# The second join of a blocked triangular inverse as 64x64 tiles, with shorter norms and split substitution steps

**Trace summary.** One profiled execution on the slowest core, in us unless ns is written; L12 is line 12 of the kernel. 1 busy time (PEld: TensorE's weight loads), 2 busy tenths in 40 slices (PEclk: granted clock), 3 DMA queues, 4 the chain that ended last, 5 costly groups with the idle time before them and its releaser, 6 DMA issues.

```text
span 151.9 us, 3290 instructions; the slowest of 8 cores (150.7 to 151.9 us)
## 1 busy us (share of the span) xinstructions
PE 138.2 (91%) x1092; PEld 121.7 (80%) x1092; DVE 123.4 (81%) x321; ACT 114.8 (76%) x342; POOL 73.6 (48%) x119
## 2 busy tenths in 40 slices
PE   7889998897999999999579999999989999998980
PEld 7779785696898888843179999999989999887970
DVE  0637998899889899999999799998389795797653
ACT  3133899999885569999899999899968755514661
POOL 7733999869986999999940650610030000000000
PEclk9999999999999999999965999999999999999999
DMA  5780842643104445451039850000044000000000
GB/s 112 247 290 12 263 154 70 211 140 94 44 4 138 145 152 167 134 170 69 0 88 321 227 201 0 4 0 0 0 142 140 0 6 0 0 0 0 4 0 35
DMA packets 3888, 14.38 MB, mean 95 GB/s; under 512 B 416, under 2 KB 928, under 8 KB 3488
## 3 DMA queue, kind: packets, MB, share of 16 engines
q1 hardware_dynamic: 3872, 14.17, 29.9%
HBM read 14.04 MB, written 0.13 MB: 93 GB/s over the span
## 4 chain that ended last, share of the span: by engine, by line
PE 52%; DVE 29%; ACT 10%; issue 4%; DMA 2%; DVEq 0%; ACTq 0%
PE work L615 12%; PE pair L615 11%; DVE pair L1124 7%; DVE prod L1120 7%; PE proj L615 6%; PE proj L793 5%; PE proj L581 4%; DVE Lneg L1250 3%; PE work L633 3%; DMA x_sb<-in_x 2%; PE work L822 2%; ACT chan_k L875 2%; PE work L688 2%; ACT Lneg L970 2%; DVE chan_k L349 2%
## 5 line engine op out<-in xcount | busy, mean ns | idle before, releaser
L581 PE MATMUL proj<-yo,w_raw 128*128 128x256 f32 (+1 forms) x192 | 37.8, 347 | 1.5 <-DVE chan_k L349 1.4
L581 PEld LDWEIGHTS proj<-yo,w_raw 128*128 128x128 f32 x192 | 31.4, 190 | 6.1 <-DVE chan_k L349 2.4
L349 DVE SCALAR_TENSOR_TENSOR chan_v<-raw_v,small,chan_v 128x255 f32<-128x255 f32 (+2 forms) x48 | 20.4, 495 | 0.1
L349 DVE SCALAR_TENSOR_TENSOR chan_k<-proj,small,chan_k 128x255 f32<-128x255 f32 (+2 forms) x48 | 19.0, 472 | 1.2 <-ACT chan_k L875 1.1
L444 POOL TENSOR_TENSOR chan_q<-chan_q,shifted 128x256 f32<-128x256 f32 x24 | 17.5, 728 | 1.9
L467 POOL TENSOR_TENSOR chan_q<-chan_q,eg 128x512 f32<-128x512 f32 x4 | 5.6, 1394 | 26.0 <-PE pair L633 12.6
L439 POOL TENSOR_TENSOR shifted<-raw_q,small 128x256 f32<-128x256 f32 x24 | 14.7, 613 | 0.0
L1124 DVE TENSOR_TENSOR pair<-prod,pair 128x31 f32<-128x31 f32 (+15 forms) x31 | 10.7, 346 | 1.1
L1120 DVE TENSOR_TENSOR prod<-lb,pair 128x31 f32<-128x31 f32 (+15 forms) x31 | 10.5, 338 | 1.1
L875 ACT ACTIVATE chan_k<-proj,small 128x256 f32<-128x256 f32 x16 | 6.6, 474 | 3.6 <-PE proj L581 3.6
L581 PE MATMUL proj<-w_raw,yo 128*128 128x512 f32 x16 | 7.6, 605 | 1.2 <-ACT zs L1020 1.1
(11 more groups left out here) (283 smaller groups left out, 391.7 us busy)
## 6 DMA issues: line engine op xcount, KB each, us to landing
w_raw<-in_w_pieces SPq DMA_DIRECT2D x16, 512.0 KB, 4.1
ffn_raw<-in_w_ffn SPq DMA_DIRECT2D x3, 1024.0 KB, 11.2
w_o<-in_w_out SPq DMA_DIRECT2D x4, 512.0 KB, 5.2
x_sb<-in_x SPq DMA_DIRECT2D x1, 256.0 KB, 3.5
small<-in_small SPq DMA_DIRECT2D x1, 144.5 KB, 3.3
out<-x_sb SPq DMA_DIRECT2D x1, 128.0 KB, 2.0
```

The costliest lines, as they stand in the source:

```text
L349: engine.scalar_tensor_tensor(out=acc, in0=src, scalar=w_conv[:, s, h, TAPS - 1 - back:TAPS - back], in1=acc, op0=ALU.mult, op1=ALU.add).t ...
L581: ins = pe.matmul(ps, a, b, start=(i == 0), stop=(i == len(terms) - 1))
```

**Starting point.**

| what | value |
|---|---|
| time, median of 3 runs | 153.76 us (153.38 to 153.94) |
| the profiled execution, span of the slowest core | 151.9 us (cores 150.7 to 151.9) |
| TensorE matmuls busy | 138.2 us (91%), 1092 records |
| VectorE busy | 123.4 us (81%), 321 instructions |
| ScalarE busy | 114.8 us (76%), 342 instructions |
| GpSimd busy | 73.6 us (48%), 119 instructions |
| chain that ended last | PE 52%, DVE 29%, ACT 10%, issue 4%, DMA 2% |
| of it in the substitution | L1124 7%, L1120 7% |
| granted TensorE clock | 0.9 or more in all 40 slices but two (0.6 and 0.5), at 76 to 83.5 us |

**Reference program.**

```python
q, k = l2norm(q), l2norm(k)                 # x * rsqrt(sum(x*x) + 1e-6), per head
Tm = -einsum('bhnik,bhnjk->bhnij', k_beta, k) * decay        # strictly lower part
inv = solve_triangular(eye - Tm, eye, lower=True, unit_diagonal=True)
u, w = inv @ v_beta, inv @ (k_beta * exp(gc))
# scan over chunks: v_new = u - w @ S; out = q*exp(gc) @ S + attn @ v_new; S is updated
core = weight * out * rsqrt(mean(out*out) + 1e-6) * silu(z)
x = x + layernorm(core @ W_out)
x = x + layernorm((silu(xn @ wu.T) * (xn @ wg.T)) @ wd.T)      # ternary wu, wg, wd
```

**Modification.**

- Join level 1 reads only the 64 rows that hold data. Unit u writes its result to the half of the PSUM partitions that u % 2 names. `LM` reads rows 64 to 127 for every unit; `MY` reads rows and writes partitions of the same half. For this `X` is laid out in halves by unit, `Y1` becomes one tile of 4 groups with two units side by side, and the zero fill of their lower halves (`pad`) goes.
- The evictions of level 1: `LM` is one copy over 128 partitions, `MY` two copies of 64. The transposes `YX` and the copies `lift` become two each.
- Substitution steps with m(32 - m) of at least 100 elements are done as two halves of the rows: multiply, multiply, add, add. The first multiply of the next step waits only for the first add.
- Norms: the epsilons move into the bias of the logarithm, `knorm` has two operations in place of three, `ss` goes, and `negk` moves from the VectorE (in `kq`) to the GpSimd (in `kroot`).
- Join level 0 is unchanged.

```diff
     "vector": """
         xnT gate_ins gates gc proj.K.0 proj.K.1 proj.K.2 proj.K.3 proj.K.4 proj.K.5 proj.K.6 proj.K.7 knorm.0
         gram.0.0 gram.0.1 knorm.1 gram.1.0 gram.1.1 knorm.2 gram.2.0 gram.2.1 knorm.3 gram.3.0 gram.3.1 pack.3.1
-        pack.3.3 blocks sub.0.62 flip.1 flip.0 proj.V.0 proj.V.1 proj.V.2 YX.0.0 kq.0 kq.1 YX.0.1 proj.V.3
-        proj.V.4 proj.V.5 kq.2 YX.0.2 YX.0.3 proj.V.6 proj.V.7 ye.0 ye.1 kq.3 total kS.0 kS.1 ss.Q.0 ye.2 ss.Q.1
-        below.0 digits.0 fac.0 ye.3 fac.1 ss.Q.2 o.0 o.1 kS.2 kS.3 below.1 digits.1 fac.2 o.2 ss.Q.3 fac.3 o.3
+        pack.3.3 blocks sub.0.31 flip.1 flip.0 proj.V.0 proj.V.1 proj.V.2 YX.0.0 kq.0 kq.1 YX.0.1 proj.V.3
+        proj.V.4 proj.V.5 kq.2 YX.0.2 YX.0.3 proj.V.6 proj.V.7 ye.0 ye.1 kq.3 total kS.0 kS.1 ye.2
+        below.0 digits.0 fac.0 ye.3 fac.1 o.0 o.1 kS.2 kS.3 below.1 digits.1 fac.2 o.2 fac.3 o.3
         below.2 digits.2""",
     "gpsimd": """
-        clear fours rows.0 rows.1 rows.2 rows.3 preset masks.0 masks.1 masks.2 masks.3 consts pad proj.Q.0
+        clear fours rows.0 rows.1 rows.2 rows.3 preset masks.0 masks.1 masks.2 masks.3 consts proj.Q.0
         proj.Q.1 pack.0.0 pack.0.1 pack.0.2 pack.0.3 pack.1.0 pack.1.1 pack.1.2 pack.1.3 pack.2.0 pack.2.1
         pack.2.2 pack.2.3 pack.3.2 proj.Q.2 proj.Q.3 proj.Q.4 proj.Q.5 proj.Q.6 kroot.0 proj.Q.7 place.0 kp.0
...
@@ -322,6 +321,16 @@
 
         def chunks(s, g, par):
             return chan_q[:, heads(g), :] if s == Q else chan[s][:, heads(g), par * P:(par + 1) * P]
+
+        def half_of(side):
+
+            return slice(side * P // 2, (side + 1) * P // 2)
+
+        def lift(b, side):
+
+            at, to = slice(BLK * b, BLK * b + BLK), P // 2 * side + BLK * b
+            x_b = X[to:to + BLK].rearrange("p g (h i) c -> p (g h) i c", i=2)
+            return x_b[:, :, side, at], xm[at, 0].rearrange("p (m i) c -> p m i c", i=2)[:, :, side, :]
 
         def bank_of(step):
...
@@ -467,19 +476,23 @@
                 pool.tensor_tensor(q, q, eg[:, g], ALU.mult).then_inc(kp_ready, 1)
 
 
-            pool.memset(eps[:], LN_EPS).then_inc(consts_step, 1)
+            for i, value in enumerate((LN_EPS, L2_EPS, L2_EPS * DH * RMS_EPS)):
+                pool.memset(eps[:, i:i + 1], value).then_inc(consts_step, 1)
             pool.memset(upper[:], 1.0).then_inc(consts_step, 1)
-            pool.wait_ge(consts_step, 4)
+            pool.wait_ge(consts_step, 6)
             select(upper[:], 0, [[1, P]], -1, ALU.is_ge, 0.0)
...
@@ -511,14 +524,12 @@
                     pool.wait_ge(fours_step, 4)
                     pool.tensor_copy(chosen_rows[0:P // 2], of_four[0:P // 2].unsqueeze(2)
                                      .broadcast_to([P // 2, 2 * NG, P])).then_inc(fours_step, 1)
-                elif name == "pad":
-
-                    pool.memset(X[P // 2:], 0.0).then_inc(padded, 1)
-                    pool.memset(Y[1][P // 2:], 0.0).then_inc(padded, 1)
                 elif name == "preset":
                     pool.wait_ge(xn_ready, 1)
-                    pool.memset(Y[0][:], 0.0).then_inc(y_preset, 1)
-                    pool.memset(X[0:BLK, :, :, BLK:], 0.0).then_inc(y_preset, 1)
+                    pool.memset(Y0[:], 0.0).then_inc(y_preset, 1)
+                    for side in range(2):
+                        pool.wait_ge(y_preset, side + 1)
+                        pool.memset(X[P // 2 * side:P // 2 * side + BLK, :, :, BLK:], 0.0).then_inc(y_preset, 1)
                 elif name == "proj":
                     convolve(*step[1:])
                 elif name == "rows":
...
-                    pool.tensor_copy(X[at, :, :, at].rearrange("p g u c -> p (g u) c"), xm[at, 0]).then_inc(lifted[g], 1)
+                    for side in range(2):
+                        to, of = lift(g, side)
+                        pool.tensor_copy(to, of).then_inc(lifted[g], 1)
                 elif name == "kroot":
 
+                    two = slice(2 * g, 2 * g + 2)
+                    pool.wait_ge(gate_act, 6)
+                    pool.wait_ge(norm_step, N_NORM * (2 * g + 2))
+                    pool.tensor_tensor(negk[:, two], negc[:, two, 1], egc[:].rearrange("p (g h) -> p g h", h=HG)[:, two],
+                                       ALU.mult).then_inc(negk_ready, 1)
                     pool.wait_ge(rs_ready, g + 1)
                     for i in range(2 * g, 2 * g + 2):
                         pool.tensor_tensor(fk[:, i], rs[:, i], beta[:, :, heads(i)], ALU.mult).then_inc(fk_ready, 1)
...
-                elif name == "LM":
-
-                    pe.wait_ge(m_cleared, 1)
-                    pe.wait_ge(m_made[0], g + 1)
-                    pe.wait_ge(placed[2], 1)
-                    pe.wait_ge(placed[3], 1)
-                    each(step, lambda u: [(l_g[:, u, low], m_g[:, u, high])], P // 2, UG)
                 elif name == "MY" and lv == 0:
 
                     pe.wait_ge(y_made[0], g - g % 2 + 2)
                     pe.wait_ge(flipped, 2)
                     each(step, lambda u: [(xm[:, 0, UG * g + u, :], y_g[:, u, :])], P // 2, UG)
-                elif name == "MY":
-
-                    pe.wait_ge(padded, 2)
-                    pe.wait_ge(y_made[1], g + 1)
-                    pe.wait_ge(x_made[0], g + 1)
-                    pe.wait_ge(lifted[0], 1)
-                    pe.wait_ge(lifted[1], 1)
-                    each(step, lambda u: [(x_g[:, u, :], y_g[:, u, :])], P // 2, UG)
+                else:
+                    if name == "LM":
+                        pe.wait_ge(m_cleared, 1)
+                        pe.wait_ge(m_made[0], g + 1)
+                        pe.wait_ge(placed[2], 1)
+                        pe.wait_ge(placed[3], 1)
+                    else:
+                        pe.wait_ge(y_preset, 3)
+                        pe.wait_ge(y_made[1], ORDINAL["LM", 1, g])
+                        pe.wait_ge(x_made[0], g + 1)
+                        pe.wait_ge(lifted[0], 2)
+                        pe.wait_ge(lifted[1], 2)
+                    ps = bank(step)
+                    for u in range(UG):
+                        side = half_of(u % 2)
+                        dst = ps[side, u // 2 * (P // 2):(u // 2 + 1) * (P // 2)]
+                        if name == "LM":
+                            ins = pe.matmul(dst, Lneg[high, g, u, low], M[high, g, u, high], start=True, stop=True)
+                        else:
+                            ins = pe.matmul(dst, X[side, g, u, :], Y1[side, g, u // 2, :], start=True, stop=True)
+                    ins.then_inc(work_filled, 1)
 
             def idle_bank(at):
 
...
 
-            def inverse_root(x, log, y, log_done, done, count):
-
-                act.activation(log, x, ACT.Ln).then_inc(log_done, 1)
+            def inverse_root(x, log, y, log_done, done, count, bias, scale=1.0):
+
+                act.activation(log, x, ACT.Ln, bias=bias, scale=scale).then_inc(log_done, 1)
                 act.wait_ge(log_done, count)
                 act.activation(y, log, ACT.Exp, scale=-0.5).then_inc(done, 1)
 
...
-                    act.wait_ge(ss_read[K], 2 * g + 1 + 1)
+                    for a in range(2):
+                        act.wait_ge(k_summed[a], 2 * g + 2)
                     inverse_root(kss[:, two].rearrange("p g a h -> p (g a h)"), log_k[:, at],
-                                 rs[:, two].rearrange("p g a h -> p (g a h)"), log_k_done, rs_ready, g + 1)
+                                 rs[:, two].rearrange("p g a h -> p (g a h)"), log_k_done, rs_ready, g + 1,
+                                 eps[:, 1:2])
                 elif name == "fac":
 
                     act.wait_ge(rms_step, g + 1)
-                    inverse_root(rms[:, g], log_o[:, HG * g:HG * (g + 1)], fac[:, g], log_o_done, fac_ready, g + 1)
+                    inverse_root(rms[:, g], log_o[:, HG * g:HG * (g + 1)], fac[:, g], log_o_done, fac_ready, g + 1,
+                                 eps[:, 2:3], 1.0 / DH)
                 elif name == "pack":
                     pack(*step[1:])
                 elif name == "silu_set":
...
-                    act.activation(Y[1][0:P // 2, g % 2], by_unit(step)[0:P // 2], ACT.Copy).then_inc(y_made[1], 1)
+                    ps = filled(step).rearrange("p a b -> p (a b)")[:, 0:HG * P // 2]
+                    act.activation(Y1[:, g].rearrange("p m c -> p (m c)"), ps, ACT.Copy).then_inc(y_made[1], 1)
                 elif name == "MY" and step[1] == 0:
 
                     ps = by_unit(step)
@@ -1045,7 +1075,11 @@
                                    ACT.Copy).then_inc(m_made[0], 1)
                 elif name == "MY":
 
-                    act.activation(M[0:P // 2, g, :, P // 2:], by_unit(step)[0:P // 2], ACT.Copy).then_inc(m_made[1], 1)
+                    ps = filled(step).rearrange("p a b -> p (a b)")[:, 0:HG * P // 2]
+                    ps = ps.rearrange("p (m c) -> p m c", c=P // 2)
+                    m_g = M[0:P // 2, g].rearrange("p (m i) t -> p m i t", i=2)
```

(120 more changed lines are left out.)

1 line of the change is left out of this document (removed).

**Forecast.** No single engine was taken to bound the kernel: a serial VectorE substitution chain, then matmuls and ScalarE evictions side by side, both nearly full. Gains of 0.15 + 1 + 0.5, about 1.6 us, gave 152.1 us, range 150.4 to 153.7 us.

**Effect.** The kernel now needs 1.2% less time.

The kernel after takes 151.97 us (median of 4 runs, 151.66 to 152.33) against 153.63 us for the kernel before on the same chip. The ratio is 0.9876, with a 95% interval of 0.983 to 0.9921: faster by 1.2%. That is 1.9 us by the ratio and 1.7 us by the two medians, inside the forecast range.

A forecast was written before the change was run, and what follows sets the result against it.

The forecast's parts named there:

- three terms: Gains at the end: 0.15 us from the joins' earlier start, 1 us from the second join, 0.5 us from the output step.
- an earlier start of the joins: First join: its evictions start only about 0.15 us earlier, since the ScalarE began placing the inverse right after its SiLU.
- what the tiles bring: Second join: overlapping MY tiles save 0.4 us in each of four steps, LM nothing; of 1.6 us about 1 us arrives.
- the one operation fewer in the last norm before the gram is hidden: Last norm before the gram: its saved operation is hidden with most of the VectorE's gain, so no separate gain was counted.
- the rival named: Second-level pairs: granted clock falls on smaller tiles, two pairs cost some 1 us more each, ending at 155 us; slower 0.09.
- The substitution: VectorE's substitution: 25 split steps save 0.1 us each, 2 to 2.5 us in all, most of it not on the path.
- The output stage: Output step: small operation L1239, 1.23 us beside a GpSimd operation, goes away; the next input comes about 0.5 us earlier.

**Why the prediction was right, and where its steps were not.**

The forecast was 152.1 us and 151.97 us was measured, but two of its three terms were mis-sized. What an earlier start of the joins brings was put about 1 us too low, what the tiles bring about 1 us too high; that the two cancelled is luck.

**The main cause.** The shorter norms make the kernel faster. With them alone the kernel took 152.06 us, ratio 0.990 (0.987 to 0.993), as good as the whole change (0.9876, 0.983 to 0.9921). With them taken out of the whole change it took 155.14 us, 1.1% more than before. Two thirds come from the key norm: fused from three operations to two and nothing else changed, the kernel took 152.26 us, ratio 0.993, and the work ahead of the substitution was 1.0 us shorter on all cores. A third comes from the query norm and the last factor `negk`: with them changed too, the output stage starts 0.56 us earlier.

**The step that failed: "the one operation fewer in the last norm before the gram is hidden".** The prediction put the start of the joins only 0.15 us earlier. It looked at the last group, where the operation is 0.17 us, and at the ScalarE, which seemed to set the start of the joins. But the ScalarE's list is fed by the same projections, and those stood behind the norms of the key groups 0 and 1. These took 1.27 and 1.25 us, and take 0.86 and 0.48 us: 0.67 us are the operations that are gone, and 0.51 us come from a first operation that waits less for the end of a GpSimd product, which was no part of the plan. The first join's start, counted from the start of the work, came 1.1 us earlier, and not 0.15 us. A wait that looks like another engine's pace late in the kernel was set by a small operation 30 us ahead of it.

**The tiles: the mechanism held, and the size that reaches the end did not.** The forecast was that 64x64 tiles save 1.6 us in the second join, none of it in `LM`, and bring 1 us at the end. On the TensorE more was saved than that: about 0.5 us in each of eight steps, since `LM` was halved too (32 records 1.15 us, 2.08 us before) although both its tiles read the same rows. None of it arrived. With the old second join put back the kernel took 151.97 us, the same. Two things stand against it in the traces. The ScalarE is busy for 39.5 of the 42 us from 70 to 112 us on one core (40.0 with the norms alone changed), and it has no less to do for the join: its copy of `LM` was forecast to be 0.2 us shorter and is, but that of `MY`, forecast at 0.15 us more, costs 0.3 us more from start to start. On that core the TensorE waits 2.8 us for it where it waited for nothing, on the others 1.1 to 1.8 us. And the clock falls a second time. How the loss divides between the two is not shown.

**The clock: the rival named came true in part.** The prediction's way to the other side was a lower clock on smaller tiles. It came: between 87 and 107 us the granted clock fell to 0.50 for a while, on all 8 cores of each of the three kernels that had the tiles and no fillers, and on no core of the four kernels without the tiles. Its price was half of what was feared: 1.05 us on the core where it can be compared cleanly (29.82 against 28.77 us from the first join to the first state, `st`), hardly anything where it falls beside waits for the ScalarE, and at most 0.2 us on the four cores whose clock had been low for long already in the first join (29.9 against 29.7 to 29.9 us). The forecast had feared 2 us and the loss of the gains; the gains of the tiles were lost, those of the norms stayed. (Its 155 us is 153.76 us and 2 us, less the 0.65 us of the other two terms; with every gain lost the sum is 155.8 us.) Whether the small tiles or the waits bring the clock down is open: with 22 matmuls that compute nothing needed put into the waits six of 8 cores still had it, and the time was 152.62 us. Small tiles alone do not always do it: on one core of the kernel after and on one of the kernel with the norms alone the clock stayed up through the first join, which works on 32-wide tiles. With tiles and split but the old norms these costs met a further wait of the VectorE for the GpSimd: on four cores the TensorE then waited 1.5 to 1.8 us ahead of one `MY`, and on three of these the clock stayed low twice as long. These are the cores that need 30.6 to 32.1 us for the joins, and they make that kernel slower than the kernel before; that the wait brought the longer spell is not shown.

**The substitution: the path right, the size a little short.** Doing its steps in two halves was to save 2 to 2.5 us on the VectorE with hardly any at the end. It takes 20.3 us, 23.3 us before, and brings the first join 0.08 us earlier. Without the split the kernel took 152.27 us. The VectorE's taps behind it, its part of the convolution, start 3.7 us earlier (73.69 against 77.36 us on core 1), but 18 of them take 9.34 us where they took 7.40; they now run beside the GpSimd's convolution, which ends at 76.5 us. With everything but the split they take 7.56 us.

**The output stage: right.** The removed 1.2 us operation (the query epsilon, `qe`) was put at 0.5 us, and the stretch from the first `st` to the first `o` went from 8.44 to 7.9 us in the median. With the key norm alone changed it stayed at 8.44 us. The small operation had waited for a GpSimd product of 1.27 us: on all 8 cores it started 0.06 to 0.07 us after the product and ended 0.02 to 0.03 us after it. This agrees with the Trainium skill, "SBUF — State Buffer", "Summary: rules for kernel authors": when the VectorE is in a two-port mode, or has two SBUF inputs while the GpSimd reads SBUF, the one of the two that issues second is blocked fully until the first is done.

**What to carry to other kernels.**

An operation on 4 or 8 elements a partition can cost 0.6 to 1.2 us if it runs beside a GpSimd operation; look for tiny operations whose duration is several times that of their twins, compare their ends with those of the other engine's operations, and ask what stands behind them. When matmuls get shorter, check first who evicts them: if that engine is already full, the time turns into waits of the TensorE, and the waits may bring a lower clock later. A change made of three parts is worth taking apart, even where the total comes out as forecast: here one part earned everything, and the other two together, without it, cost 1.6 us.

**What the runs showed of the hardware.**

Two 64x64 tiles that read the same 64 rows and write different halves of PSUM overlapped as well as two on different rows: 36 ns a record for `LM` (1.15 us for 32), 36 ns for two `MY` steps back to back (89.25 to 90.40 us) and 43 ns for one alone (0.68 us for 16), 65 ns before (2.08 us for 32). That it is the alternation and not the smaller tile was not tried by itself. It is what the rows suggest, since in the first join a record with 64 columns through a 128x32 tile takes 67 ns (1.08 us for 16), no less than through 128x64. The Trainium skill, "TensorE: Matmul & The Clock Gate", "Part 3: Packing small matmuls — row/col tiling", tells of such a gain for tiles on different columns alone, 2.38 times with three of them; here it was 2.08/1.15 = 1.8 times with two.

Dependent VectorE operations in two interleaved pairs ran without the waits between them: 0.2 us in sum over 56 adds, 1.1 us over 31 before, and 3.0 us less for the substitution in all, a little more than the 2 to 2.5 us worked out from the spacing of other operations.
